# A GRU with a ternary feed-forward block: bias matmuls on 128 rows, first step pass by pass, three PSUM banks in turn, other places for the quantising

**Trace summary.** How to read it: one execution, slowest core, us unless ns; L and a number is a source line. 1 busy time by engine, 2 the same in 40 slices (tenths; PEclk the granted TensorE clock), 3 DMA queues, 4 the chain that set the end, 5 groups by cost and what they waited for, 6 DMA issues and landing times.

```text
span 367.5 us, 5464 instructions
## 1 busy us (share of the span) xinstructions
PE 352.6 (96%) x2040; PEld 300.2 (82%) x2044; DVE 229.7 (62%) x438; ACT 212.4 (58%) x406; POOL 170.8 (46%) x144
## 2 busy tenths in 40 slices
PE   8999999799869999999999999999999999999995
PEld 3777878577759888888888888988888888888885
DVE  6587878779746655565557656575557555555643
ACT  4566665685645655555564665565563665545650
POOL 1021212145364444625555444534574555788881
PEclk9999999999999999999999999999999999999996
DMA  7990000000440100040000100010000000010101
GB/s 240 370 389 4 3 1 2 0 0 2 171 172 2 57 0 3 1 153 20 3 0 2 57 0 2 0 60 1 2 0 39 20 0 2 1 57 2 57 3 57
DMA packets 5570, 17.92 MB, mean 49 GB/s; under 512 B 420, under 2 KB 2084, under 8 KB 5032
## 3 DMA queue, kind: packets, MB, share of 16 engines
q1 hardware_dynamic: 5544, 17.58, 12.6%
HBM read 13.38 MB, written 4.19 MB: 48 GB/s over the span
## 4 chain that ended last, share of the span: by engine, by line
PE 84%; DVE 5%; ACT 5%; issue 2%; DMA 1%; POOL 0%; SPq 0%; DVEq 0%
PE ps_out L762 16%; PE ps_gate L722 14%; PE ps_up L722 12%; PE ps_rz L656 7%; PE ps_rz L657 6%; PE ps_rz L661 6%; PE ps_n L656 3%; PE ps_n L657 3%; PE ps_n L661 3%; PE ps_rz L722 2%; PE ps_hT L715 2%; DMA work<-in_L_cond_W_ih_dram 1%; PE ps_up L656 1%; PE ps_up L661 1%; PE ps_gate L775 1%
## 5 line engine op out<-in xcount | busy, mean ns | idle before, releaser
L265 POOL TENSOR_TENSOR hid_lo<-work,hid_hi 128x512 fp32r<-128x512 f32 x63 | 83.0, 1318 | 121.6 <-ACT hid_hi L332 121.6
L487 DVE TENSOR_TENSOR work<-work,ps_gate 128x512 f32<-128x512 f32 x64 | 43.8, 685 | 45.2 <-ACT work L328 44.5
L272 POOL TENSOR_TENSOR sq_sum<-sq_sum,work 128x512 f32<-128x512 f32 x54 | 71.6, 1327 | 0.0
L722 PE MATMUL ps_gate<-st_hi,wguT 128*128 128x512 f32 x128 | 50.5, 394 | 0.0
L722 PE MATMUL ps_gate<-st_lo,wguT 128*128 128x512 f32 x128 | 50.3, 393 | 0.0
L722 PE MATMUL ps_up<-st_hi,wguT 128*128 128x512 f32 x110 | 44.0, 400 | 4.8 <-DVE work L497 4.8
L332 ACT CAST hid_hi<-work 128x512 fp32r<-128x512 f32 x63 | 38.8, 615 | 16.8 <-DVE work L497 16.8
L328 ACT ACTIVATE work<-ps_gate 128x512 f32<-128x512 f32 x64 | 37.8, 591 | 18.4 <-PE ps_gate L722 18.3
L722 PE MATMUL ps_up<-st_lo,wguT 128*128 128x512 f32 x110 | 43.2, 392 | 0.0
L497 DVE TENSOR_TENSOR work<-work,ps_up 128x512 f32<-128x512 f32 x55 | 37.8, 687 | 8.6 <-PE ps_up L722 6.4
L762 PEld LDWEIGHTS ps_out<-wpT,hid_hi 128*128 128x128 f32 x256 | 37.9, 189 | 5.5 <-DVE o_st L512 1.0
(11 more groups left out here) (139 smaller groups left out, 751.5 us busy)
## 6 DMA issues: line engine op xcount, KB each, us to landing
out_dram<-o_st SPq DMA_DIRECT2D x7, 512.0 KB, 2.6
xT_all<-in_x_dram SPq DMA_DIRECT2D x1, 3072.0 KB, 17.9
x_ring<-in_x_dram SPq DMA_DIRECT2D x1, 3072.0 KB, 10.6
x_ring<-in_L_ffn_w_gate_up_dram SPq DMA_DIRECT2D x4, 512.0 KB, 9.7
x_ring<-in_L_ffn_w_proj_dram SPq DMA_DIRECT2D x2, 512.0 KB, 10.2
x_ring<-in_x_dram SPq DMA_DIRECT2D x1, 1024.0 KB, 5.6
work<-in_L_cond_W_ih_dram SPq DMA_DIRECT2D x2, 384.0 KB, 4.1
work<-in_L_cond_W_hh_dram SPq DMA_DIRECT2D x2, 384.0 KB, 5.7
```

What stands on the lines that cost most here:

```text
L265: nc.gpsimd.tensor_tensor(hid_lo[:, j % RING], hid[:, j % 2], f32(hid_hi[:, j % RING]), ALU.subtract).then_inc(hid_lo_ok, 1)
L272: nc.gpsimd.tensor_tensor(sq_sum[:], sq_sum[:], hid_sq[:, j % 2], ALU.add).then_inc(sq_added, 1)
L487: nc.vector.tensor_tensor(gsg[:, j % 2], sg[:, j % 2], ps_gate[:, j % 2], ALU.mult).then_inc(gsg_ok, 1)
L722: mm = pe.matmul(bank, w, group_state(part, G, k), start=(k == 0 and i == 0), stop=(k == KD - 1 and i == 1))
```

**Old kernel.**

| | value |
|---|---|
| time, median of 3 runs | 368.87 us |
| the profiled execution's own time | 369.26 us |
| its span in the trace | 367.5 us |
| TensorE busy (matmul) | 352.6 us, 96% |
| VectorE, ScalarE, GpSimd busy | 229.7, 212.4, 170.8 us |
| TensorE busy, 0 to 20 us | 17.3 of 20 us |
| TensorE busy, 130 to 290 us | 160.0 of 160 us |
| chain that ended last, by engine | PE 84%, DVE 5%, ACT 5% |
| granted TensorE clock, mean of the span | 0.992 of full speed |

**Task.**

```python
def cell(h, x):
    gi = x @ W_ih + b_ih
    gh = h @ W_hh + b_hh
    i_r, i_z, i_n = jnp.split(gi, 3, axis=-1)
    h_r, h_z, h_n = jnp.split(gh, 3, axis=-1)
    r = jax.nn.sigmoid(i_r + h_r)
    z = jax.nn.sigmoid(i_z + h_z)
    n = jnp.tanh(i_n + r * h_n)
    return (1.0 - z) * n + z * h

def ternary_quant(w_fp32, g=64):
    w = w_fp32.astype(jnp.bfloat16)
    w_g = w.reshape(-1, g)
    scale = jnp.clip(jnp.mean(jnp.abs(w_g), axis=-1, keepdims=True), 1e-08, None)
    q = jnp.clip(jnp.round(w_g / scale), -1, 1)
    w_hat = (q * scale).reshape(w.shape)
    return w + jax.lax.stop_gradient(w_hat - w)

# hs: the states of all 32 steps, (128, 32, 256); H = 1024
gate, up = jnp.split(hs @ ternary_quant(w_gate_up).T, 2, axis=-1)
h = jax.nn.silu(gate) * up
out = x + rms_norm(h) @ ternary_quant(w_proj).T
```

**Change tried.**

- The two bias rows are stored in a tile of 128 partitions whose other rows are zero, and the bias matmul contracts over all 128 rows.
- Step 0 has functions of its own, in which each pass is issued as soon as its part of the weights is cast. The bias tiles for the later steps are made and copied later, the first group sums are issued ahead of step 1's input products, and 18 warm-up matmuls become 9.
- Gate and up products go in turn through three PSUM banks (four with ps_rz in the last two groups). The sums of squares move to the bank of the transposes, and the up product U0 stands ahead of the transposes.
- The ternary threshold is found as scale - |w| < |w|, with no halved scale. A unit takes six VectorE operations instead of seven.
- Units 4 and 5 are quantised at the ends of steps 8 to 10.

```diff
@@ -20,9 +20,9 @@
-PE_BEFORE = [["C6", "G0", "in", "C7", "S"], ["G2", "U2", "in", "D0"],
+PE_BEFORE = [["C6", "G0", "in", "C7", "S", "U0"], ["G2", "U2", "in", "D0"],
              ["G4", "U4", "in", "D2"], ["G6", "U6", "in", "G7", "D4", "U7"]]
-PE_AFTER = [["U0", "n", "G1", "U1"], ["n", "G3", "U3", "D1"], ["n", "G5", "U5", "D3"], ["n", "D5"]]
+PE_AFTER = [["n", "G1", "U1"], ["n", "G3", "U3", "D1"], ["n", "G5", "U5", "D3"], ["n", "D5"]]
@@ -58,10 +58,11 @@
         ps_n = psum("ps_n", [P, 512])
-        ps_gate = psum("ps_gate", [P, 2, 512])
-        ps_up = psum("ps_up", [P, 512])
+        ps_ffn = psum("ps_ffn", [P, 3, 512])
         ps_out = psum("ps_out", [P, GS, D])
-        ps_hT = psum("ps_hT", [P, KD, P])
+        ps_t = psum("ps_t", [P, 512])
+        ps_hT = ps_t[:, 0:D].rearrange("p (k b) -> p k b", k=KD)
+        ps_sq = ps_t[:, D:D + GS]
@@ -73,8 +74,8 @@
         wh_lo = sb("wh_lo", [P, KD, G3], F32R)
-        b_split = sb("b_split", [2, 4 * D], F32R)
-        neg_ones = sb("neg_ones", [2, P], F32R)
+        b_split = sb("b_split", [P, 4 * D], F32R)
+        neg_ones = sb("neg_ones", [P, P], F32R)
         bias = sb("bias", [P, 2, 512])
...
@@ -159,19 +160,30 @@
         def rz_bank(t):
-            return ps_up if early(t) and t % 2 else ps_rz
+            return ps_ffn[:, 2, :] if early(t) and t % 2 else ps_rz[:]
         def n_bank(t):
-            return ps_gate[:, 0, :] if early(t) and t % 2 else ps_n[:]
+            return ps_ffn[:, 0, :] if early(t) and t % 2 else ps_n[:]
+        def product(G, j, kind):
+            return 2 * HT * G + 2 * j + ("gate", "up").index(kind)
+        FIRST_ALONE = 2 * HT * (NG - 2)
+        def product_bank(p):
+            if p < FIRST_ALONE:
+                return ps_ffn[:, p % 3, :]
+            turn = (p - FIRST_ALONE) % 4
+            return ps_rz[:] if turn == 0 else ps_ffn[:, (FIRST_ALONE + turn - 1) % 3, :]
+        def gate_bank(G, j):
+            return product_bank(product(G, j, "gate"))
         def up_bank(G, j):
-            free = G >= NG - 2 and j % 2 or G == NG - 3 and j == HT - 1
-            return ps_rz if free else ps_up
-        def sq_bank(G):
-            return ps_n[:, 0:GS] if G >= NG - 3 else ps_gate[:, 1, 0:GS]
+            return product_bank(product(G, j, "up"))
...
@@ -369,9 +381,6 @@
                 nc.scalar.copy(wi_hi[:, k], wi[:, k]).then_inc(wi_hi_ok, 1)
-            act.wait_ge(biased, 1)
-            nc.scalar.copy(bias[:, 0, :], ps_gate[:, 1, :]).then_inc(bias_ok, 1)
-            nc.scalar.copy(bias[:, 1, :], q_sums[:, 0, :]).then_inc(bias_ok, 1)
             act.wait_ge(ld_cT, 16)
@@ -380,6 +389,11 @@
+            def bias_tile():
+                act.wait_ge(biased, 1)
+                nc.scalar.copy(bias[:, 0, :], ps_ffn[:, 1, :]).then_inc(bias_ok, 1)
+                nc.scalar.copy(bias[:, 1, :], ps_t[:]).then_inc(bias_ok, 1)
             for t in range(LEAD):
@@ -387,6 +401,8 @@
                     q_means(u)
+                else:
+                    bias_tile()
                 z_gate(t)
@@ -422,23 +438,22 @@
                 if t == LEAD + 1:
-                    q_signs(4)
+                    q_weights(4)
+                if t == LEAD + 3:
+                    q_weights(5)
                 if s == 3:
...
                 state_hi(t)
-                if t == LEAD + 3:
-                    q_weights(5)
                 hidden_parts(G, 2 * s)
...
                 if t == LEAD:
+                    q_signs(4)
                     q_abs_of(5)
                 if t == LEAD + 1:
-                    q_weights(4)
-                if t == LEAD + 2:
                     q_signs(5)
...
@@ -518,21 +533,14 @@
                 dve.wait_ge(q_mean_ok, u + 1)
-                nc.vector.tensor_scalar(q_half[:], q_mean[:], 1e-8, 0.5, ALU.max, ALU.mult)
-                nc.vector.tensor_scalar(q_scale[:], q_mean[:], 1e-8, None, ALU.max).then_inc(q_half_ok, 1)
+                nc.vector.tensor_scalar(q_scale[:], q_mean[:], 1e-8, None, ALU.max).then_inc(q_scale_ok, 1)
...
-                dve.wait_ge(q_half_ok, u + 1)
-                if u:
-                    dve.wait_ge(q_w_ok, u)
-                nc.vector.tensor_tensor(q_keep[:], q_half[:], q_abs[:, u % 2], ALU.is_lt).then_inc(q_keep_ok, 1)
-                dve.wait_ge(q_keep_ok, u + 1)
-                nc.vector.tensor_tensor(q_hat[:], q_keep[:], q_scale[:], ALU.mult).then_inc(q_hat_ok, 1)
-            def difference(u):
-                dve.wait_ge(q_hat_ok, u + 1)
-                nc.vector.tensor_tensor(q_diff, q_hat[:], q_abs[:, u % 2], ALU.subtract).then_inc(q_diff_ok, 1)
+                dve.wait_ge(q_scale_ok, u + 1)
+                nc.vector.tensor_tensor(q_diff, q_scale[:], q_abs[:, u % 2], ALU.subtract).then_inc(q_diff_ok, 1)
+                dve.wait_ge(q_diff_ok, u + 1)
+                nc.vector.tensor_tensor(q_keep[:], q_diff, q_abs[:, u % 2], ALU.is_lt).then_inc(q_keep_ok, 1)
@@ -540,20 +548,28 @@
                 dve.wait_ge(q_mag_ok, u + 1)
+                dve.wait_ge(q_keep_ok, u + 1)
+                nc.vector.tensor_tensor(q_kept[:], q_keep[:], q_mag, ALU.mult).then_inc(q_kept_ok, 1)
+                dve.wait_ge(q_kept_ok, u + 1)
                 dve.wait_ge(q_sign_ok, u + 1)
-                nc.vector.tensor_tensor(q_keep[:], q_mag, q_sign[:], ALU.mult).then_inc(q_signed_ok, 1)
+                if u:
+                    dve.wait_ge(q_w_ok, u)
+                nc.vector.tensor_tensor(q_signed[:], q_kept[:], q_sign[:], ALU.mult).then_inc(q_signed_ok, 1)
             nc.vector.memset(q_keep[:], 0.0).then_inc(warm_ok, 1)
+            dve.wait_ge(warm_ok, 1)
+            nc.vector.tensor_copy(b_split[:], q_keep[:].rearrange("p a c -> p (a c)")).then_inc(b_zero_ok, 1)
             dve.wait_ge(consts, 3)
-            nc.vector.tensor_scalar(neg_ones[:], ident[0:2, :], 0.0, -1.0, ALU.mult, ALU.add)
+            nc.vector.tensor_scalar(neg_ones[:], ident[:], 0.0, -1.0, ALU.mult, ALU.add)
             dve.wait_ge(ld_b, 32)
...
             dve.wait_ge(b_hi_ok, 1)
-            nc.vector.scalar_tensor_tensor(out=b_split[:], in0=f32(b_hi), scalar=ident[0:2, 1:2], in1=b_all,
+            dve.wait_ge(b_zero_ok, 1)
+            nc.vector.scalar_tensor_tensor(out=b_split[0:2, :], in0=f32(b_hi), scalar=ident[0:2, 1:2], in1=b_all,
                                            op0=ALU.mult, op1=ALU.subtract).then_inc(b_split_ok, 1)
...
@@ -594,16 +609,6 @@
                     input_lo(t + 2)
-                if t == LEAD:
-                    scales(4)
-                if t == LEAD + 1:
-                    difference(4)
-                    magnitude(4)
-                if t == LEAD + 2:
-                    ternary(5)
-                if t == LEAD + 3:
-                    magnitude(5)
-                    signed(5)
                 gated(G, 2 * s)
@@ -619,12 +624,16 @@
                 if t == LEAD:
+                    scales(4)
                     ternary(4)
+                    magnitude(4)
+                    signed(4)
                 if t == LEAD + 1:
-                    signed(4)
                     scales(5)
+                    ternary(5)
                 if t == LEAD + 2:
-                    difference(5)
+                    magnitude(5)
+                    signed(5)
                 if G and s == 0:
@@ -663,10 +672,11 @@
             def bias_rows(dst, cols, start):
                 return pe.matmul(dst, neg_ones[:], b_split[:, cols], start=start, stop=False, skip_group_check=True)
...
             def seed_rz(t):
-                bias_rows(rz_bank(t)[:], RZ, True)
+                bias_rows(rz_bank(t), RZ, True)
...
@@ -711,6 +721,8 @@
                 pe.wait_ge(h_ok, t + 1)
+                if t % GS == 0 and t > LEAD:
+                    pe.wait_ge(ms_ok, (t - LEAD) // GS)
                 for k in range(KD):
@@ -723,30 +735,25 @@
+            def bank_free(p):
+                q = p - (3 if p < FIRST_ALONE else 4)
+                if q >= 0 and p != FIRST_ALONE:
+                    pe.wait_ge(hid_ok if q % 2 else gsg_ok, q // 2 + 1)
             def gate_product(G, j):
-                n = 8 * G + j
                 if G == 0 and j in (0, 4):
                     pe.wait_ge(q_w_ok, 1 if j == 0 else 4)
-                if j == 1 and 0 < G < NG - 2:
-                    pe.wait_ge(ms_ok, G)
                 if j == 0:
...
                     pe.wait_ge(h_lo, GS * (G + 1) + 1)
-                if n >= 2:
-                    pe.wait_ge(gsg_ok, n - 1)
-                hidden_product(ps_gate[:, j % 2], G, j, gate)
+                bank_free(product(G, j, "gate"))
+                hidden_product(gate_bank(G, j), G, j, gate)
             def up_product(G, j):
-                n = 8 * G + j
                 if G == 0 and j in (0, 4):
                     pe.wait_ge(q_w_ok, 2 if j == 0 else 5)
-                if G == NG - 3 and j == HT - 1:
-                    pe.wait_ge(rz_ok, T)
-                elif G >= NG - 2:
-                    pe.wait_ge(hid_ok, n - 1)
```

(103 more changed lines are left out.)

**Estimate beforehand.** TensorE, busy without a gap from 130 to 290 us, was to keep that stretch; gains ahead of it, 3.3 (start) + 4.2 (early steps) + 3.5 (change-over) = 11.0 us off 368.9, give 357.9 us, range 353.5 to 363.

**Outcome.** Run time went down by 2.8%.

The changed kernel takes 358.94 us (median of 4 runs, 358.56 to 359.62) against 368.89 us of the kernel before in the same session: ratio 0.9722, 95% interval 0.9689 to 0.9756. The profiled execution took 358.56 us, its span is 356.7 us against 367.5 us.

What follows compares the result with a forecast made beforehand.

Steps and rivals of the forecast that it cites:

- the early steps: Eight early GRU steps: cheaper bias matmuls and n seeds save 0.6 us in each of seven steps, 4.2 us.
- the change-over: 70 to 110 us: three banks spare TensorE's waits for ps_up, quantising goes behind the state's low part; 3.5 of 6.9 us.
- The part behind the change-over: TensorE busy without a gap from 130 to 290 us; the diff takes no columns there, so its length stays.
- The start: Up to step 1: passes run under the wh_lo casts, sums come earlier, bias copies leave the load path; 3.3 us gained.
- TensorE's part of the saving: Each early step: 0.7 us less TensorE time with 128 rows, 0.4 at the rz seed, 0.3 at the n seeds.
- The way to the other side: Strongest counter-case: clock falls and recurrence is held back, taking all of the gain, about 371 us; slower 0.03.
- a fallen clock: Part of the 371 us counter-case: the removed warm-up matmuls leave gaps in which the clock falls.
- a held-up recurrence: Part of the 371 us counter-case: six quantising ops in a row at the end of step 8 hold back the recurrence.

**Why the prediction came out right, and which terms were off.**

The forecast was 357.9 us, as 11.0 us off; measured were 358.94 us, 10.0 us off by the medians and 10.8 us by the traces. The total is close because two errors cancel, and that is luck: the early steps gave 1.6 us less than forecast and the change-over 1.9 us more. The main causes of the gain, by what the kernel took with each part alone undone: with the last two units quantised at their former places 365.55 us (6.6 us more), with two-row bias matmuls 362.69 us (3.8 more), with the former PSUM banks and the product U0 behind the transposes 360.88 us (1.9 more), with the former step 0 360.40 us (1.5 more). The kernel before ran 1.4 us slower beside these tests than beside the changed kernel; by the ratios to it they are 6.3, 3.4, 1.4 and 0.8 us more, and the last two are not clear of noise. Of the banks' share, 1.7 us of waits in the trace are made by the test itself. The shares don't add to the gain: the first overstates it, as said below.

**The part behind the change-over keeps its length.** Right. From the transposes of step 13 to the end it is 241.5 us before and 241.8 us after.

**The start, 3.3 us forecast.** 3.05 us measured at the transposes of step 1 (24.17 to 21.12 us). With the former step 0 alone they stand at 22.75 us, and in the kernels that share the changed start at 21.02 to 21.73 us, so its new form is worth 1.0 to 1.7 us. With two-row bias matmuls alone they stand at 22.00 us, and from step 0 to step 1 that kernel takes 5.70 us against 5.24, so 0.46 us of this term is padding. The split of the rest is not shown. The weight casts left the chain as foreseen. What was not foreseen is the next limit: ScalarE takes the magnitudes of weight unit 0, which land at 11.68 us, ahead of the first r gate (12.76 us).

**The early steps, 0.6 us in each of seven, 4.2 us in all.** The mechanism was right, its size was off: 2.64 us over steps 2 to 7 (35.42 to 32.78 us), 0.44 us a step. Only these six steps lie behind step 1 and have bias matmuls on TensorE; the seventh is step 1, which the start already holds, and step 7 to step 8 takes 6.80 us in both kernels. With two rows put back steps 2 to 7 took 35.41 us, so padding is the whole of it. TensorE's part of the saving is 0.6 us a step where 0.7 was forecast: the bias matmul and its follower take 0.23 us each instead of 0.43, and the two n seeds together 0.23 instead of 0.43. But I took too little off for what stands behind it. In every second step the chain now leaves TensorE and goes through the state's low part, two quantising operations (0.61 and 0.68 us) and the candidate on VectorE; in the others it leaves TensorE behind the last state product. From there a shorter TensorE gives nothing.

The Trainium skill, TensorE: Matmul & The Clock Gate, LDWEIGHTS (loading the stationary operand), has a load's time depend on its columns and not its rows; the trace agrees, 0.18 us for 2 rows and 0.19 for 128. The same page, Step-by-step: what each phase is for, says that a load is pulled ahead of running matmuls when the row groups don't conflict or when it goes to the background buffer. The traces show the pull-ahead with 128 rows (0.11 to 0.23 us) and its loss on both sides of a two-row matmul; which of the two conditions fails there no run shows.

**The change-over, 3.5 us, credited to the three banks first.** This step failed. Measured were 5.44 us (steps 8 to 13, 59.63 to 54.19 us), and the banks were the wrong main cause. With the former banks and the former place of U0 the stretch took 55.40 us, 1.2 us more. In it TensorE has a wait of 0.35 us that the test itself made and one of 0.79 us at step 8's transposes that U0 now fills, and it waits 1.0 us less at the group sums, so little is left for the banks. With the last two units quantised at their former places, but their group sums as changed, it took 57.78 us, 3.59 us more, with the clock at 1.00 throughout; with the sums at their former place too it took 62.94 us, in a profiled run that was about 2 us over that kernel's others.

I read "TensorE waits for the hidden product to free ps_up" as a shortage of banks. But the hidden product was late because VectorE, which works in order, had quantising operations of up to 1.8 us ahead of the gate's product in the middle of steps 10 and 11. The kernel before, step 10, VectorE and then the TensorE matmul that waited for L497:

```profile
88.64 1.78 DVE L529 TENSOR_TENSOR q_keep<-q_half,q_abs 128x1024 bf16<-128x1024 bf16 x1
90.45 1.67 DVE L531 TENSOR_TENSOR q_hat<-q_keep,q_scale 128x1024 bf16<-128x1024 bf16 x1
92.04 0.67 DVE L487 TENSOR_TENSOR work<-work,ps_gate 128x512 f32<-128x512 f32 x1
92.75 0.69 DVE L497 TENSOR_TENSOR work<-work,ps_up 128x512 f32<-128x512 f32 x1
```

```profile
93.49 0.50 PE L722 MATMUL ps_up<-st_hi,wguT 128*128 128x512 f32 x1 [1.77 <-DVE work L497]
```

Three banks don't help when the gate's product itself is late. TensorE's waits for VectorE's gate and hidden products, 60 to 115 us, sum to 4.8 us in the kernel before, 1.6 with the change, 2.5 with the former banks, 5.3 with the former places and 6.6 with both. So the places are worth some 4 us of these waits and the banks about 1. At the ends of the steps the next state product keeps TensorE busy meanwhile.

The 6.6 us of the former places are more than the change-over gained, so the new threshold looks worse at the former places than the old one: with former places and banks both, the stretch took 62.77 us where the kernel before took 59.63. It needs two operations behind the magnitude instead of one, and these stood in the middle of step 11, where TensorE's wait grew from 2.23 to 3.91 us and the granted clock then fell to 0.57 for 4 us. So fewer operations in all, six for seven, gave nothing in the early steps; what they give at the new places no run shows.

**The way to the other side.** The forecast named a fallen clock and a held-up recurrence as the way to 371 us. The first didn't come: with nine warm-up matmuls the granted clock is 1.00 in all windows up to 330 us. The second came small. Step 8 to step 9 takes 11.46 us, and 9.90 us in the kernel whose last units are quantised at the former places with the group sums as changed. Of these 1.56 us nearly 1 is TensorE's wait for the group sums (1.16 against 0.21 us), where ScalarE now takes the signs ahead of the magnitudes, and 0.6 are two waits behind the six VectorE operations in a row. So up to 1.5 us may be left there; no run tried it.

**What to carry to other kernels.**

When a fast engine waits for a buffer, look at what the releasing engine did just before the release: if unrelated work stood ahead of it in its order, move that work. Here more buffers cured about 1 us of the waits and the move some 4. Then look at what the moved work holds up at its new place. A matmul of a few rows inside a stream of full ones can be dearer than the same with zero rows padded to 128; compare start times of loads and matmuls in the timeline. And when several microseconds come off one engine in a recurrence, count what the next chain leaves of them before crediting all.

**What the hardware showed.**

**A two-row matmul among full ones costs twice.** With 512 columns it is 0.43 us for the matmul and 0.43 for its follower, where 0.23 each is usual; 0.44 us a step in this kernel.

**VectorE's operations with two SBUF inputs wait for GpSimd.** The bf16 operation of 128 x 1024 takes 0.68 us with GpSimd idle, as at 66.01 us below, and 1.67 us beside it. VectorE and then GpSimd in the timeline of the changed kernel:

```profile
63.69 0.69 DVE L541 TENSOR_TENSOR o_st<-q_scale,q_abs 128x1024 bf16<-128x1024 bf16 x1
64.42 1.67 DVE L543 TENSOR_TENSOR q_keep<-o_st,q_abs 128x1024 bf16<-128x1024 bf16 x1
66.01 0.68 DVE L547 TENSOR_TENSOR o_st<-q_abs,o_st 128x1024 bf16<-128x1024 bf16 x1
```

```profile
64.05 1.49 POOL L277 TENSOR_TENSOR hid_lo<-work,hid_hi 128x512 fp32r<-128x512 f32 x1 [7.65 <-ACT hid_hi L344]
```

GpSimd ends at 65.54 us, and VectorE's operation 0.55 us behind that. The Trainium skill, SBUF — State Buffer, Who interferes with whom, says that a VectorE instruction with two SBUF inputs contends with a GpSimd instruction that reads SBUF, and that the lock is exclusive; the trace agrees with its 0.68 and 1.67 us. It makes the place of a quantising operation matter twice: the same one costs 1 us more where GpSimd is at work. An operation with one input can be held too: the one that clips the scale took 0.42 us at 61.05 us and 1.51 us at 75.76 us, beside GpSimd, in the run with the former places and the sums as changed.

**A wait can cost more than itself.** In the run with units 4 and 5 quantised at their former places the granted clock was 0.57 over 4 us (most of that time at the lower level, 1.2 GHz) behind a wait of 2.3 us and again behind one of 1.8 us, and 512-column matmuls followed each other in 0.43 instead of 0.23 us. With former places and banks both it fell so behind a wait of 3.9 us. With only the group sums at their new place, waits of 1.8 and 3.2 us brought no fall in that trace. When it falls is not settled by these runs.
